# Mamba scan: every second state of one tile is summed by ScalarE and GpSimd, with moved projections and a softplus in two parts

### Which function is being tuned?

```python
def mamba_block(x, ip_w, cw, cb, xp_w, dtp_w, dtp_b, A_log, Dp, op_w):
    B, S, _ = x.shape
    xz = jnp.einsum('bsd,ed->bse', x, ip_w)
    xi, z = jnp.split(xz, 2, axis=-1)
    xt = xi.transpose(0, 2, 1)
    conv = jax.lax.conv_general_dilated(xt, cw[:, None, :], (1,), [(DC_ - 1, 0)], feature_group_count=DI_) + cb[:, None]
    xi = jax.nn.silu(conv.transpose(0, 2, 1))
    xdbl = jnp.einsum('bse,fe->bsf', xi, xp_w)
    dt, Bm, Cm = jnp.split(xdbl, [DR_, DR_ + DS_], axis=-1)
    dt = jax.nn.softplus(jnp.einsum('bsr,er->bse', dt, dtp_w) + dtp_b)
    A = -jnp.exp(A_log)
    dA = jnp.exp(dt[..., None] * A)
    dBu = dt[..., None] * Bm[:, :, None, :] * xi[..., None]

    def step(h, t):
        da, dbu, c = t
        h = da * h + dbu
        return (h, jnp.einsum('bes,bs->be', h, c))
    h0 = jnp.zeros((B, DI_, DS_), x.dtype)
    _, ys = jax.lax.scan(step, h0, (dA.transpose(1, 0, 2, 3), dBu.transpose(1, 0, 2, 3), Cm.transpose(1, 0, 2)))
    y = ys.transpose(1, 0, 2) + xi * Dp
    y = y * jax.nn.silu(z)
    return jnp.einsum('bse,de->bsd', y, op_w)
```

### What does the change do?

The tile 1 of every odd state is scaled by ScalarE (`odd_scaled`) and summed by GpSimd in `yq` (`add_odd`), and `yq` is added to `yt` once per item. VectorE's `add` leaves those tiles out. The input projections move from places 6, 8, 10, 12 to 6, 8, 12, 16, the turning back of y from 14, 16, 18, 20 to 10, 14, 18, 20. The projections' output `xc` gets two buffers of its own in place of those of `yg`, and the waits between the two fall away. The softplus of dt, one instruction over four blocks at place 46, becomes one over two blocks at place 42 and one at 46. The sums of `tiles_p` stay as they are.

```diff
--- before.py
+++ after.py
@@ -1475,16 +1475,17 @@
             kept = sb("kept", [P, DS, NE])
             yt, yp = sb("yt", [P, 2, 2, DI]), sb("yp", [P, 2, DI])
             ys = sb("ys", [P, 2, DI])
+            yo, yq = sb("yo", [P, 2, DI]), sb("yq", [P, DI])
             yg = sb("yg", [P, NE, BANK])
-            xc = yg
+            xc = sb("xc", [P, 2, BANK])
             eps2 = sb("eps", [P, 1])
             half_bias = sb("half_bias", [P, NE])
             DECAY, SUMS, TURN_D, TURN_P, SIDES = (0, 1, 2), (3, 4), 5, 6, (7,)
             LAST = DS - 1
-            VAR, IN, YF, CONV, XD = 1, (6, 8, 10, 12), (14, 16, 18, 20), (22, 25, 28, 31), 34
-            DTP, BCT, SOFT, OUT, Z = 37, 44, 46, (58, 61), (47, 50, 53, 55)
+            VAR, IN, YF, CONV, XD = 1, (6, 8, 12, 16), (10, 14, 18, 20), (22, 25, 28, 31), 34
+            DTP, BCT, SOFT, OUT, Z = 37, 44, (42, 46), (58, 61), (47, 50, 53, 55)
             U, CUT = (51, 53, 55, 57), 58
             SPARE_SUM = 8
@@ -1517,6 +1518,10 @@
                 if (g, e) in ((0, 2), (0, 3)):
                     return head_gathered[e - 2], own
                 return x_gathered[e % 2], gathered(g, e) - (own if g else 0)
+            def odd_state(n, t):
+                return t == 1 and n % 2 == 1
...
@@ -1545,7 +1550,7 @@
                         sp.wait_ge(act_done, pr.act.at(f"{g} in {e} out"))
                         for lo, hi, at in pieces(g):
-                            sp.dma_start(line[e][:, at:at + hi - lo], xc[:, e, lo:hi]).then_inc(x_written[e % 2], 16)
+                            sp.dma_start(line[e][:, at:at + hi - lo], xc[:, e % 2, lo:hi]).then_inc(x_written[e % 2], 16)
                     def gather(g, e):
@@ -1699,7 +1704,8 @@
                         if freed:
                             pe.wait_ge(*freed)
                         if e == 0:
-                            pe.wait_ge(dve_done, pr.dve.at(f"{g} y {LAST} {tiles_d(g)[-1]}"))
+                            pe.wait_ge(dve_done, pr.dve.at(f"{g} y {LAST} 0"))
+                            pe.wait_ge(pool_done, pr.pool.at(f"{g} odd states added"))
                             pe.wait_ge(act_done, pr.act.at(f"{g} sum {len(tiles_p(g)) - 1} out"))
                         for t in tiles_d(g):
                             mm = nc.tensor.transpose(s[:, t * P:(t + 1) * P], yt[:, g % 2, t, e * P:(e + 1) * P], ident)
@@ -1746,7 +1752,9 @@
                     def turn(g, n, t):
-                        if t in tiles_d(g):
+                        if odd_state(n, t):
+                            s, freed = turn_d.take(f"{g} ht {n} {t}", pr.act, f"{g} yo {n}")
+                        elif t in tiles_d(g):
                             s, freed = turn_d.take(f"{g} ht {n} {t}", pr.dve if n else pr.act, f"{g} y {n} {t}")
                         else:
                             s, freed = turn_p.take(f"{g} ht {n} {t}", pr.act, f"{g} ys {n} {t}")
@@ -1842,6 +1850,18 @@
                                              scale=bc[:, g % 2, t, DR + DS + n:DR + DS + n + 1], bias=0.0)\
                             .then_inc(act_done, pr.act.step(f"{g} ys {n} {t}"))
+                    def odd_scaled(g, n):
+                        act.wait_ge(pe_done, pr.pe.at(f"{g} ht {n} 1"))
+                        if n == 1 and g:
+                            act.wait_ge(pool_done, pr.pool.at(f"{g - 1} odd states added"))
+                        if n >= 7:
+                            act.wait_ge(pool_done, pr.pool.at(f"{g} yq {n - 4}"))
+                        dst = yq[:, :] if n == 1 else yo[:, n // 2 % 2, :]
+                        nc.scalar.activation(dst, bank(TURN_D), ACT.Identity,
+                                             scale=bc[:, g % 2, 1, DR + DS + n:DR + DS + n + 1], bias=0.0)\
+                            .then_inc(act_done, pr.act.step(f"{g} yo {n}"))
                     def first(g, k):
                         t = tiles_d(g)[k]
@@ -1896,11 +1916,9 @@
                         for j in range(NE):
                             if q == IN[j] + 1:
                                 act.wait_ge(pe_done, pr.pe.at(f"{g} in {j}"))
-                                if g >= 3:
-                                    act.wait_ge(pe_done, pr.pe.at(f"{g - 3} out 1"))
-                                elif g:
-                                    act.wait_ge(x_written[j % 2], written(g - 1, j))
-                                nc.scalar.activation(xc[:, j, 0:w], full(f"{g} in {j}")[:, 0:w], ACT.Copy)\
+                                if g or j >= 2:
+                                    act.wait_ge(x_written[j % 2], written(g, j - 2) if j >= 2 else written(g - 1, j + 2))
+                                nc.scalar.activation(xc[:, j % 2, 0:w], full(f"{g} in {j}")[:, 0:w], ACT.Copy)\
                                     .then_inc(act_done, pr.act.step(f"{g} in {j} out"))
                             if q == CONV[j] + 1:
                                 if g >= 2:
@@ -1928,10 +1946,12 @@
                                 act.wait_ge(pe_done, pr.pe.at(f"{g} in {NE + j}"))
                                 nc.scalar.activation(zs[:, g % 2, j, 0:w], full(f"{g} in {NE + j}")[:, 0:w], ACT.Tanh, scale=0.5)\
                                     .then_inc(act_done, pr.act.step(f"{g} in {NE + j} out"))
-                        if q == SOFT:
-                            act.wait_ge(act_done, pr.act.at(f"{g} dt {NE - 1} in"))
-                            nc.scalar.activation(dt[:, g % 2, :, 0:w], dt[:, g % 2, :, 0:w], ACT.Softplus)\
-                                .then_inc(act_done, pr.act.step(f"{g} dt"))
+                        for i in range(2):
+                            if q == SOFT[i]:
+                                act.wait_ge(act_done, pr.act.at(f"{g} dt {2 * i + 1} in"))
+                                v = dt[:, g % 2, 2 * i:2 * i + 2, 0:w]
+                                nc.scalar.activation(v, v, ACT.Softplus)\
+                                    .then_inc(act_done, pr.act.step(f"{g} dt" if i else None))
                         if q == XD + 2:
                             act.wait_ge(pe_done, pr.pe.at(f"{g} xd"))
                             if g:
@@ -1968,10 +1988,13 @@
                                     scaled(*before, 1)
                                 if before[1] == 0:
                                     first(before[0], 1)
+                                if odd_state(before[1], 1):
+                                    odd_scaled(*before)
                             side(NE * n + e, *neighbours(g))
                         before = (g, n)
                     for k in range(len(tiles_p(before[0]))):
                         scaled(*before, k)
+                    odd_scaled(*before)
                     for q in range(NE * DS):
                         side(q, ITEMS - 1, None)
@@ -1986,8 +2009,6 @@
                                     if (e, post > 0) == (0, True):
                                         dve.wait_ge(pe_done, pr.pe.at(f"{post - 1} out 1"))
                                     dve.wait_ge(pe_done, pr.pe.at(f"{post} yf {e}"))
-                                    if post + 2 < ITEMS:
-                                        dve.wait_ge(x_written[e % 2], written(post + 2, e))
                                     nc.vector.scalar_tensor_tensor(yg[:, e, 0:w], xi[:, post % 2, e, 0:w],
                                                                    vec2(post, "D", e), s, ALU.mult, ALU.add)\
                                         .then_inc(dve_done, pr.dve.step(f"{post} yd {e}"))
@@ -2058,13 +2079,14 @@
                     def add(g, n, t):
                         y, c = yt[:, g % 2, t, :], bc[:, g % 2, t, DR + DS + n:DR + DS + n + 1]
-                        if n == 0:
+                        if n == 0 or odd_state(n, t):
                             return
                         dve.wait_ge(pe_done, pr.pe.at(f"{g} ht {n} {t}"))
-                        if n == 1:
+                        past = n - 1 if t == 0 else n - 2
+                        if past == 0:
                             dve.wait_ge(act_done, pr.act.at(f"{g} y 0 {t}"))
                         else:
-                            dve.wait_ge(dve_done, pr.dve.at(f"{g} y {n - 1} {t}"))
+                            dve.wait_ge(dve_done, pr.dve.at(f"{g} y {past} {t}"))
                         nc.vector.scalar_tensor_tensor(y, bank(TURN_D), c, y, ALU.mult, ALU.add)\
                             .then_inc(dve_done, pr.dve.step(f"{g} y {n} {t}"))
@@ -2131,6 +2153,19 @@
                             pool.wait_ge(dve_done, pr.dve.at(f"{g} xi {NE - 1}"))
                         nc.gpsimd.tensor_tensor(us[:, g % 2, e, 0:w], dt[:, g % 2, e, 0:w], xi[:, g % 2, e, 0:w], ALU.mult)\
                             .then_inc(pool_done, pr.pool.step(f"{g} u {e}"))
+                    def add_odd(g, n):
+                        pool.wait_ge(act_done, pr.act.at(f"{g} yo {n}"))
+                        if n > 3:
```

(13 more changed lines are left out.)

### What does the profiler show before the change?

The page is one execution under the profiler, slowest core; times in us unless marked ns, Lnnn a source line. Parts: engine busy times, 40 slices in busy tenths (PEclk is TensorE's granted clock), DMA queues, the critical chain, the costliest instruction groups (busy, mean ns, idle before and its releaser), DMA issues. The chain is left out here.

```text
span 4337.9 us, 52333 instructions
## 1 busy us (share of the span) xinstructions
PE 3670.0 (85%) x16920; PEld 1925.3 (44%) x16920; DVE 3014.9 (70%) x4072; ACT 2371.5 (55%) x4513; POOL 2112.3 (49%) x2144
## 2 busy tenths in 40 slices
PE   7989999999987688888888878887888768778786
PEld 4435444444443344444444444454444434344443
DVE  4517344373453499998999999999999966464653
ACT  3334233242331577777777677777777736354462
POOL 1104012030120488887888877887788843132231
PEclk9999999999998799999999999999999989898998
DMA  3110000000000533232332233322432110000000
GB/s 150 39 58 1 10 10 1 10 11 10 5 1 10 143 94 89 72 89 83 93 88 74 85 91 88 88 85 72 114 84 82 58 49 1 7 1 7 1 6 5
DMA packets 134302, 224.09 MB, mean 52 GB/s; under 512 B 19152, under 2 KB 118736, under 8 KB 125200
## 3 DMA queue, kind: packets, MB, share of 16 engines
q1 hardware_dynamic: 134032, 220.74, 17.4%
HBM read 190.45 MB, written 30.24 MB: 51 GB/s over the span
## 5 line engine op out<-in xcount | busy, mean ns | idle before, releaser
L2102 POOL TENSOR_TENSOR m_db<-m_u,m_bb 128x512 f32<-128x512 f32 (+1 forms) x1280 | 1464.4, 1163 | 401.4 <-DVE m_hh L2053 398.6
L2053 DVE TENSOR_TENSOR_SCAN m_hh<-psum,m_kept,m_db 128x512 f32<-128x512 f32 (+1 forms) x1024 | 1195.8, 1204 | 22.7 <-ACT psum L1829 21.7
L1829 ACT ACTIVATE psum<-m_dt,m_am 128x512 f32<-128x512 f32 (+1 forms) x1280 | 817.6, 645 | 315.6 <-DVE m_hh L2053 312.4
L1758 PE MATMUL psum<-cst,m_hh 128*128 128x128 f32 x4608 | 652.2, 283 | 316.9 <-DVE m_yt L2068 243.7
L1758 PEld LDWEIGHTS psum<-cst,m_hh 128*128 128x128 f32 x4608 | 523.8, 144 | 725.9 <-DVE m_yt L2068 488.1
L1768 PE MATMUL psum<-m_ys,cst 128*128 128x512 f32 x1024 | 545.8, 616 | 0.0
L2068 DVE SCALAR_TENSOR_TENSOR m_yt<-psum,m_bc,m_yt 128x512 f32<-128x512 f32 x600 | 439.4, 732 | 51.8 <-PE psum L1758 49.4
L833 POOL TENSOR_SCALAR a_pr<-a_pr,a_ri 128x512 f32<-128x512 f32 x256 | 173.8, 692 | 600.6 <-DVE a_ri L647 600.6
L1841 ACT ACTIVATE m_ys<-psum,m_bc 128x512 f32<-128x512 f32 x512 | 345.8, 675 | 32.8 <-PE psum L1758 31.1
L833 POOL TENSOR_SCALAR c_pr<-c_pr,c_ri 128x512 f32<-128x512 f32 x256 | 172.3, 692 | 345.5 <-DVE c_ri L766 345.5
L687 ACT ACTIVATE a_pr<-psum,a_mx 128x512 f32<-128x512 f32 x256 | 173.4, 682 | 265.7 <-DVE a_mx L637 265.7
(11 more groups left out here) (245 smaller groups left out, 5503.1 us busy)
## 6 DMA issues: line engine op xcount, KB each, us to landing
m_bb<-b_rows SPq DMA_DIRECT2D x48, 1024.0 KB, 4.7
m_bb<-b_rows SPq DMA_DIRECT2D x32, 768.0 KB, 4.3
m_xr<-x_line SPq DMA_DIRECT2D x120, 192.0 KB, 4.1
m_xr<-x_line SPq DMA_DIRECT2D x128, 160.0 KB, 3.6
m_xr<-x_line SPq DMA_DIRECT2D x128, 128.0 KB, 3.4
m_xr<-x_line SPq DMA_DIRECT2D x128, 96.0 KB, 3.5
x_line<-m_yg SPq DMA_DIRECT2D x32, 192.0 KB, 3.2
m_wa<-w_in SPq DMA_DIRECT2D x4, 1376.0 KB, 7.4
```

The costliest lines, as they stand in the source:

```text
L1758: mm = nc.tensor.transpose(s[:, e * P:(e + 1) * P], hh[:, (DS * g + n) % HH, e, t * P:(t + 1) * P], ident)
L1829: nc.scalar.activation(bank(DECAY[u % len(DECAY)])[:, 0:w], dt[:, g % 2, e, 0:w], ACT.Exp, scale=am[:, layer_of(g) % 2, e * DS + n:e * DS ...
L2053: nc.vector.tensor_tensor_scan(hh[:, (DS * g + n) % HH, e, 0:w], bank(DECAY[u % len(DECAY)])[:, 0:w], db[:, u % 4, 0:w], kept[:, n, e:e + ...
L2102: nc.gpsimd.tensor_tensor(db[:, u % 4, 0:w], us[:, g % 2, e, 0:w], bb[:, at % 2, n % 4, 0:w], ALU.mult).then_inc(pool_done, pr.pool.step(f ...
```

### How long did it take before?

| | before |
|---|---|
| median of 3 runs | 4345.25 us (4341.4 to 4346.21) |
| profiled execution | 4339.66 us, span 4337.9 us |
| PE busy | 3670.0 us (85%) |
| DVE (VectorE) busy | 3014.9 us (70%) |
| ACT (ScalarE) busy | 2371.5 us (55%) |
| POOL (GpSimd) busy | 2112.3 us (49%) |
| mean granted TensorE clock | 0.957 |

### What was expected?

The prediction took VectorE's scans and adds to bound the Mamba stage. Its terms, -117 + 30 + 15 - 10 = -82 us, gave 4263 us, range 4225 to 4310.

### What happened to the run time?

Change in run time: +1.1%.

The kernel after takes 4390.88 us (median, 4387.8 to 4393.02), the kernel before 4344.68 us in the same comparison. The ratio is 1.0107 (95% interval 1.0089 to 1.0124): 46 us slower, where 82 us faster was forecast.

A forecast was written before the change was run, and what follows sets the result against it.

The forecast's parts named there:

- VectorE sets the stage's pace, so 160 adds of 732 ns less are 117 us less: Mamba stage: VectorE's scans and adds set its length, so taking 160 adds off VectorE gives -117 us.
- TensorE's and GpSimd's lags cost 15 us: Mamba stage: GpSimd and TensorE lagging were put at 0.75 us per item, an estimated 15 us.
- The 101.8 us of GpSimd per 512-wide item: GpSimd's products plus new adds per 512-wide item; claimed to fit, barely, against about 104 us of VectorE after.
- The scalings and the second pair of loads on ScalarE cost 30 us: Around the dt part: extra table loads, 2 x 1.283 us, and 5.4 us of scalings, charged 1.5 us per item.
- ScalarE was at 18.56 of 20 us around dt: ScalarE's busy time around the dt part before the change, the ground for charging it 1.5 us per item.
- Spread projections give 10 us back: Item starts: fewer bubbles and one wait for a store removed, estimated at 0.5 us per item, 10 us.
- The strongest way to the other side: In-order ScalarE: 160 scalings each delay the next decay 0.9 us, returning 144 us; about 4372 us; slower overall had 0.06.

### Why the time rose where a gain was forecast

An item is one chunk of rows in one layer, 384 or 512 rows wide; there are twenty, twelve of them 512 wide. A state is four scans of it, and an item has states 0 to 15. For each scan of VectorE, ScalarE first writes a decay (an exponential) and GpSimd a product. The stage is the Mamba block from its first scan to its last.

The main cause of the outcome is the softplus cut in two. Alone it makes the kernel 37 us slower (ratio 1.0084, 1.0069 to 1.0099); with the softplus in one piece again and the rest of the change kept, the time falls from 4390.88 to 4341.75 us, practically that of before. Each call of softplus is preceded by a table load, and the exponentials after it by another: 2 x 1.283 us around 1.06 us of work. Two halves are two such gaps in the row of decays, of 3.6 us each, where there was one of 4.5 us, and the scans wait at both: 3.01 and 0.47 us in one 512-wide item of the kernel after, where before they waited 1.75 us once. In the kernel with nothing but the halved softplus, scans wait 55.3 us for decays instead of 29.2. The first half costs most. In the traces VectorE has only 1.4 us of scans left when its load starts, against 3.9 us of work at the second and 3.5 us at the one softplus of before. Two halves directly behind each other, with one pair of loads, were not tried, nor was another place for the first half, so how much the second pair of loads costs by itself, and how much the place, stays open. Some 8 of the 49 us may not be the softplus's at all (see the end of this section).

The Trainium skill, in "ScalarE: Activation LUTs", section "What ACT_TABLE_LOAD costs", gives 1283 ns for a table load plus about 1380 ns of draining per switch. The trace agrees with the load (1283 ns in every one) and not with the rest: the instruction ahead ends 0.02 us before the load, the softplus starts 1.29 us after its load starts, and so does the decay after the load back. The measurement decides: a switch costs 1.3 us here.

The second cause is why there was no gain to set against it. The prediction summed -117 us for the adds, +30 for ScalarE, +15 for lags and -10 for the spread projections. The runs gave about -34, +69, +19 and -9. Its steps, one by one:

- *VectorE sets the stage's pace, so 160 adds of 732 ns less are 117 us less.* This step failed. With the 160 adds removed and nobody doing them, the kernel is only 34 us faster (ratio 0.9923). An add between two scans is worth 0.64 us, not 0.73, as the next scan starts that long after it; that makes 102 us. Some 68 us of them are waited away. VectorE was busy 94% of the stage, but TensorE was busy 99 to 100% in states 2, 3, 9, 10, 11 and 15 of the 512-wide items, and ScalarE 99% in state 1, behind its table loads for the next item's norm. Time saved ahead of such a place only makes the wait there longer: 0.92 us became 1.58 us where VectorE adds the layer's output to its input in state 15. The stage's average hid that the bound changes several times within an item. A sign stood in the trace of the kernel before: from 1900 to 3300 us VectorE's adds waited 37.3 us for TensorE, and the prediction passed over it.
- *TensorE's and GpSimd's lags cost 15 us.* For GpSimd alone this was near: its adds cost 19 us (ratio to the kernel before 0.9969 with the tiles scaled but not added, 1.0012 with both). For TensorE the term had next to nothing, and the 68 us of longer waits counted in the step before belong here if the saving is put at its full 102 us. The 101.8 us of GpSimd per 512-wide item do fit, as forecast: these items cost the same with its adds and without (1319.3 and 1318.4 us for all twelve). The cost lies in the 384-wide ones (750.2 against 732.1 us for all eight), and its way there is not shown.
- *The scalings and the second pair of loads on ScalarE cost 30 us.* This step failed as well, and it turned a missed gain into a loss: the scalings cost 20 us (ratio 0.9923 without them and the adds, 0.9969 with them; TensorE's wait for the scaled tile is in it) and the halved softplus 49 us on top of the rest, 69 in all. That ScalarE was at 18.56 of 20 us around dt was seen, and was the right place to look. What was missed is that the loads stop the decays as a block and have to be judged against the work that VectorE has in hand at that place (1.4 us of scans at the first half, against 3.6 us without decays), and not against the busy share.
- *Spread projections give 10 us back.* This held: moved alone, with their own buffers, they make the kernel 8 us faster (ratio 0.9976, 0.9967 to 0.9985).
- *The strongest way to the other side was each scaling holding up the next decay by 0.9 us, to 4372 us.* The scalings cost 20 us in all, 0.13 us each. That the time came out near 4372 us is chance: the slowdown came by a way the prediction had costed at a fraction.

Put one behind the other, the steps in ratios are: adds gone -0.77%, scalings +0.46%, GpSimd's adds +0.43%, moved projections -0.21% (from 1.0012 to 0.9991), halved softplus +1.16%, together +1.07%. They are successive differences, so that they add up proves nothing; what tests them is that two of them were also run alone, the moved projections at -0.24% and the halved softplus at +0.84%. The intervals of the ratios reach 0.09 to 0.17% to each side, and the third and the last step span two comparisons, so a difference of two is good to some 9 us. One part is unexplained: in the profile of after, the first instruction of the Mamba block comes at 1415.1 us against 1406.8, behind code that is the same; in the other kernels it came between 1407.2 and 1411.7. These 8 us are in the 46 us of the result and in the 49 us of the halved softplus on top of the rest, and could be most of what parts 49 from 37.

### What carries over to other kernels?

Before work is moved off the busiest engine, cut the stage into its places and ask at each which wait ends last; here, with a share of 94% over the stage, a third of the saving was all there was. Removing the work and doing it nowhere is the cheapest first experiment, since it bounds what any way of moving it can bring. Don't cut an activation that needs its own table into parts that lie apart: in this kernel the loads were paid per part, and the row of decays behind them was stopped each time. If it has to be cut, look at how much work the waiting engine has in hand at each part.

### What did the runs show of the hardware?

TensorE's granted clock falls behind such gaps. Windows of after across the first softplus half and the stretch behind it, columns as in the earlier trace rows:

```profile
2284.00:2288.00 4.00, 4.00 (x16) 1.71 (x14) 3.75 (x4) 3.62 (x6) 3.48 (x3) 1.00 0.00 0
2288.00:2292.00 4.00, 0.56 (x2) 0.00 (x0) 1.24 (x1) 3.97 (x6) 0.02 (x1) 0.83 0.70 262
2292.00:2295.00 3.00, 2.95 (x13) 2.56 (x14) 1.17 (x4) 2.59 (x5) 3.00 (x3) 0.50 0.00 0
2295.00:2298.00 3.00, 3.00 (x11) 1.86 (x11) 2.87 (x3) 2.95 (x5) 2.47 (x3) 0.58 0.01 3
```

TensorE works 0.56 of 4 us while it waits behind ScalarE's table loads, and then, when its turned tiles are wanted most, it gets a clock of 0.50 and 0.58, that is 1.2 GHz for nearly all of 6 us, busy 5.95 of them, before 1.00 (2.4 GHz) returns from 2298 us on. Eight turning products take 1.94 us there, where eight took 1.04 us in state 15 of the kernel without the adds, at a clock of 1.00, and VectorE waits for them. In the kernel before the clock was 0.50 from 2269 to 2272 us, behind the one gap there, in which TensorE worked 0.85 of 3 us. The mean over the stage was 0.97 before, 0.95 after, 0.97 with the adds gone and 0.96 with the halved softplus alone. Summed over the trace's records of the clock from 1600 to 3500 us, it stood at 0.50 for 96 us before, 195 us after, 160 us with the halved softplus alone, 102 us with the adds gone and 140 us with the tiles scaled but not added. So the clock is part of what both the halved softplus and the scalings cost; how large a part, no run shows, as none keeps the gaps and changes the clock. The Trainium skill says in "TensorE: Matmul & The Clock Gate", section "HAM oscillation — how this bites in real kernels", that idle gaps of TensorE lower its clock; these windows agree.
